# PSUM banks of an attention stage dealt out as four for scores, two for the output and two for the ring, in place of three, two and three

## What was changed

A fourth bank goes to the scores, taken from the ring. Pieces are dealt to the score banks by a count that runs on through the units, since 39 isn't a multiple of 4. In the expert tiles the transposed input uses two banks in turn in place of one, and may run one tile further ahead.

```diff
-        NS = 3
+        NS = 4
         st_ps = [ps[:, n, :] for n in range(NS)]
-        o_ps = ps[:, 3:5].rearrange("p b n -> p (b n)")
-        NR = 3
-        ring = [ps[:, 5 + n, :] for n in range(NR)]
+        o_ps = ps[:, 4:6].rearrange("p b n -> p (b n)")
+        NR = 2
+        ring = [ps[:, 6 + n, :] for n in range(NR)]
...
-        xt_ps, ht_ps, y_ps = (ps[:, 2 + n, 0:D] for n in range(3))
+        xt_ps, ht_ps, y_ps = ps[:, 2:4, 0:D], ps[:, 4, 0:D], ps[:, 5, 0:D]
...
-        cT_ps, s_ps = ps[:, 0:2, 0:D], ps[:, 5:7, 0:D]
+        cT_ps, s_ps = ps[:, 0:2, 0:D], ps[:, 6:8, 0:D]
...
                     pe.wait_ge(exped, u * NP + q - NS + 1)
...
-                    ins = M.matmul(st_ps[q % NS][:, at:at + e - c], kst[j][0:KROWS + MROWS, h, kt * P:(kt + 1) * P],
+                    ins = M.matmul(st_ps[(u * NP + q) % NS][:, at:at + e - c], kst[j][0:KROWS + MROWS, h, kt * P:(kt + 1) * P],
...
-                if not fixed(t) or t >= 1:
-                    pe.wait_ge(fxT_ready, t)
+                if not fixed(t) or t >= 2:
+                    pe.wait_ge(fxT_ready, t - 1)
                 for k in range(KD):
-                    ins = M.transpose(xt_ps[:, k * P:(k + 1) * P], fx[:, j, k * P:(k + 1) * P], ident[:])
+                    ins = M.transpose(xt_ps[:, j % 2, k * P:(k + 1) * P], fx[:, j, k * P:(k + 1) * P], ident[:])
...
-                near = st_ps[q % NS][:, 0:per * e].rearrange("p (h k) -> p h k", h=per)[:, :, 0:w]
+                near = st_ps[(u * NP + q) % NS][:, 0:per * e].rearrange("p (h k) -> p h k", h=per)[:, :, 0:w]
...
-                                     st_ps[q % NS][:, 0:per * (e - c)].rearrange("p (h k) -> p h k", h=per),
+                                     st_ps[(u * NP + q) % NS][:, 0:per * (e - c)].rearrange("p (h k) -> p h k", h=per),
...
-                nc.scalar.copy(fxT[:, j % 2].rearrange("p k s -> p (k s)"), xt_ps).then_inc(fxT_ready, 1)
+                nc.scalar.copy(fxT[:, j % 2].rearrange("p k s -> p (k s)"), xt_ps[:, j % 2, :]).then_inc(fxT_ready, 1)
```

More of the change, by code:

```diff
@@ L633, in phase_c @@
         UPTO = [sum(1 for p in PIECES if p[0] <= kt) for kt in range(T)]
-        assert NP % NS == 0
         NBIAS = [p[3] == 0 for p in PIECES]
```

## The computation

```
xn = layernorm(x)                                  # x: 8 x 1024 x 256, float32
# attention, 16 heads of 16, causal
q, k, v = heads(xn @ Wq), heads(xn @ Wk), heads(xn @ Wv); q, k = rope(q), rope(k)
scores = q @ k.T / sqrt(16) + rel_bias             # bias by distance, constant beyond 113
s = (softmax(causal(scores)) @ v) @ Wo
# mixture of 8 experts, the best 2 of each token
h = sum over its 2 experts of  w * (silu(xn @ gate) * (xn @ up)) @ down
return x + s * silu(h)
```

## Baseline

| | before |
|---|---|
| median of 3 runs | 2036.64 us (2032.73 to 2039.8) |
| profiled execution, its own time | 2034.09 us |
| its span | 2032.3 us |
| PE busy | 1737.0 us (85%) |
| DVE busy | 1494.8 us (74%) |
| ACT busy | 1056.9 us (52%) |
| POOL busy | 893.4 us (44%) |

### One profiled run, no edit

How to read it: one execution, slowest core, us unless ns; L and a number is a source line. 1 busy time by engine, 2 the same in 40 slices (tenths; PEclk the granted TensorE clock), 3 DMA queues, 4 the chain that set the end, 5 groups by cost and what they waited for, 6 DMA issues and landing times.

```text
span 2032.3 us, 34416 instructions
## 1 busy us (share of the span) xinstructions
PE 1737.0 (85%) x10133; PEld 928.2 (46%) x10133; DVE 1494.8 (74%) x4709; ACT 1056.9 (52%) x2307; POOL 893.4 (44%) x886
## 2 busy tenths in 40 slices
PE   4342499999999998999899889989988998998888
PEld 3342256666666444444444444444443444443267
DVE  5555133333356789899989989998998899899756
ACT  1010133333342466666676677667667766676642
POOL 2777500000121266556556655655665566565200
PEclk9555799999999999999999999999999999999889
DMA  5676333332244333363454345344434534353479
GB/s 181 251 268 224 121 105 105 108 108 89 79 100 94 73 75 69 62 101 54 74 91 67 64 84 83 54 95 67 70 59 89 80 57 90 66 77 69 124 229 352
DMA packets 191739, 218.91 MB, mean 108 GB/s; under 512 B 60567, under 2 KB 154010, under 8 KB 189516
## 3 DMA queue, kind: packets, MB, share of 16 engines
q1 hardware_dynamic: 178892, 182.68, 40.3%
q0 software_dynamic: 12672, 34.10, 5.1%
HBM read 95.70 MB, written 76.69 MB: 85 GB/s over the span
## 4 chain that ended last, share of the span: by engine, by line
PE 58%; DVE 18%; ACT 5%; issue 4%; DMA 2%; SPq 1%; DVEq 0%; ACTq 0%
PE c_ps L1024 11%; PE c_ps L976 11%; PE c_ps L963 9%; PE c_ps L924 8%; PE c_ps L942 7%; DVE c_ps L1163 6%; DVE c_ps L1193 6%; PE c_ps L1042 5%; ACT at_prob L1305 5%; DVE c_mp L1168 3%; PE c_ps L1092 2%; DVE c_mp L1163 2%; PE c_ps L932 2%; PE c_ps L1016 1%; PE c_ps L1034 1%
## 5 line engine op out<-in xcount | busy, mean ns | idle before, releaser
L1305 ACT ACTIVATE at_prob<-c_ps 128x512 f32<-128x512 f32 (+2 forms) x1248 | 646.8, 567 | 233.7 <-DVE c_ps L1193 210.1
L1193 DVE TENSOR_TENSOR c_ps<-c_ps,att_bias 128x240 f32<-128x240 f32 (+2 forms) x896 | 381.4, 439 | 111.2 <-PE c_ps L963 99.8
L1163 DVE CUSTOM_DVE_ANT_1 c_ps<-c_ps,att_biasT 128x512 f32<-128x512 f32 x600 | 409.4, 709 | 12.0 <-PE c_ps L942 9.2
L976 PE MATMUL c_ps<-at_prob,c_vst 128*32 128x512 f32 (+3 forms) x3072 | 329.3, 501 | 45.6 <-ACT at_prob L1305 43.9
L963 PE MATMUL c_ps<-at_qst,at_kst 99*128 99x512 bf16 (+3 forms) x1152 | 328.8, 339 | 29.3 <-ACT at_prob L1305 20.2
L942 PE MATMUL c_ps<-at_kst,at_qst 96*128 96x512 bf16 (+3 forms) x1152 | 304.3, 332 | 11.5 <-DVE c_mp L1163 10.7
L1024 PE MATMUL c_ps<-ffn_wgu,ffn_xT 128*128 x544 | 259.6, 600 | 3.1 <-ACT ffn_xT L1346 2.2
L1412 POOL TENSOR_TENSOR c_ra<-c_qkf,att_cos 128x512 f32<-128x512 f32 x64 | 81.4, 1273 | 399.1 <-ACT c_qkf L1279 399.0
L1219 DVE SCALAR_TENSOR_TENSOR ffn_th<-ffn_th,c_ps 128x256 f32<-128x256 f32 x136 | 57.3, 421 | 256.1 <-ACT ffn_th L1352 256.1
L963 PEld LDWEIGHTS c_ps<-at_qst,at_kst 99*128 99x128 bf16 x1152 | 100.9, 98 | 299.2 <-ACT at_prob L1305 166.4
L1168 DVE TENSOR_REDUCE c_mp<-c_ps 128x1 f32<-128x384 f32 (+3 forms) x352 | 217.7, 634 | 0.0
(11 more groups left out here) (146 smaller groups left out, 2417.4 us busy)
## 6 DMA issues: line engine op xcount, KB each, us to landing
at_qst<-c_part SPq DMA_DIRECT2D x144, 128.0 KB, 4.4
at_kst<-c_part SPq DMA_DIRECT2D x144, 128.0 KB, 5.8
ffn_x<-queue_x SPq DMA_DIRECT2D x136, 128.0 KB, 2.0
tiles_y<-ffn_y SPq DMA_DIRECT2D x136, 128.0 KB, 1.7
at_xb<-in_x SPq DMA_DIRECT2D x8, 1024.0 KB, 6.3
xT<-a_xT SPq DMA_DIRECT2D x8, 1024.0 KB, 12.0
att_xT<-xT SPq DMA_DIRECT2D x8, 1024.0 KB, 5.5
gate<-at_z SPq DMA_DIRECT2D x32, 256.0 KB, 2.4
```

What stands on the lines that cost most here:

```text
L976: ins = M.matmul(o_ps[32 * h:32 * h + 32, c0:c1], vst[:, g, kt, h, :], prob[:, (kt * G + h) % PS, c0 - kt * P:c1 - kt * P], start=(kt == 0 ...
L1163: ins = V.tensor_tensor_reduce(out=scores, in0=scores, in1=table, scale=1.0, scalar=LOWEST, op0=ALU.add, op1=ALU.max, accum_out=out[:, h, ...
L1193: V.tensor_tensor(near, near, bias[:, j * G + h:j * G + h + per, 0:w], ALU.add).then_inc(biased, 1)
L1305: nc.scalar.activation(prob[:, at:at + per, c:e], st_ps[q % NS][:, 0:per * (e - c)].rearrange("p (h k) -> p h k", h=per), ACT.Exp).then_in ...
```

## Forecast, written ahead of the run

The prediction took the attention to be bound by how far TensorE can run ahead of VectorE. About 40 us removed at score pieces and some 24 us added at the ring gave net 16 us less: 2021 us, range 1982 to 2060.

## Measured

Change in run time: +12.0%.

The change made the kernel slower by an eighth: 2277.52 us (2275.95 to 2283.21, 4 runs) against 2034.68 us for the kernel before (2032.7 to 2039.8, 4 runs), ratio 1.1204, 95% interval 1.117 to 1.1238.

The account below looks back on a forecast made before the run.

Parts of the forecast that it names:

- strongest way to the other side: Attention: bunched ring items stall TensorE with two banks; 2037 + 47 - 20 = 2064 us; chance of slower by over 0.3%: 0.35.
- VectorE and TensorE are both 90% busy in the attention: Attention: VectorE busy 1088 and TensorE 1085 of 1200 us; what is left is waiting for each other's banks or results.
- The score banks hold TensorE back more than the ring: Attention: score-piece weight loads wait 204 us for an exp; a fourth score bank removes about 40 of VectorE's 80 us.
- The ring's 93 us of waits may double: Attention: with two ring banks, items wait for the item two before; a quarter of the added 93 us, some 24, reaches VectorE.
- The expert tiles stay: Expert tiles: second transposed-input bank frees nothing TensorE waits for; fewer ring banks matter only in the last tiles.

## Afterwards

### Why the prediction was wrong

The prediction was 2021 us, faster by 16 us, with a range of 1982 to 2060 and 2064 for its strongest way to the other side; measured were 2277.52 us, ratio 1.1204. The main cause is the ring bank that was taken away: with the ring at two and the scores left at three banks, that loss alone, the kernel took 2282.88 us, the same as the change to within the runs' spread.

- *VectorE and TensorE are both 90% busy in the attention, so the stage is bound by how far TensorE runs ahead.* Right. VectorE's waits for scores, maxima items and turned output were 99.8 + 11.9 + 9.7 = 121 us before and 253.5 + 31.5 + 37.6 = 323 us after; these 201 us are most of the 242 us by which the span grew.
- *The score banks hold TensorE back more than the ring (204 against 93 us of waits), so a fourth one gives VectorE half of its 80 us.* Wrong, and the first step that failed. A wait of TensorE is a cost only where VectorE runs dry because of it; a TensorE that is ahead waits for an exp and loses nothing. And VectorE's 80 us at score pieces were no sign of too few score banks: before, they lay behind long work of TensorE, 1.03 us of the 3.63 us a unit at one piece behind a transpose and an output product. With four score and three ring banks (a kernel in which the output's halves share a bank and don't accumulate) TensorE's wait for an exp at the score pieces fell from 217.0 to 186.2 us in the whole execution, against its pair with three; but VectorE's idle time in a unit was 3.62 us against 3.65, and the time 0.4 to 0.6% less, 7 to 12 us where 40 were forecast.
- *The ring's 93 us of waits may double, and a quarter of the added time reaches VectorE, 24 us.* Wrong, and the step that cost the forecast its direction. In 1200 us of the attention they became 345 us, which is 3.1 us a unit before and 13.7 after. VectorE's idle time rose by 7.2 us a unit, two thirds of the added 10.6, not a quarter. The prediction held that VectorE still has the item before to work on while TensorE waits. It has, but that is one item of about 0.7 us, while behind the wait TensorE has first to do a projection of 1.4 us, an output product of about 1 us or the turning back of the output, and only then the next score piece. A unit has 4 projections, 2 transposes and 12 output products; in a ring of three a second finished item hid most of them.
- *The strongest way to the other side: bunches of ring items stall TensorE ahead of the pieces behind.* Near to what happened: TensorE stood at ring banks ahead of the pieces behind. But no bunch of three or five is needed, two row-maximum items and a projection are enough. Of its price both factors were too low: the added wait (10.6 us a unit, some 340 us in 32, against 93) and the share that reaches VectorE (two thirds against half).
- *The expert tiles stay.* Right: TensorE is busy 426 of 490 us after, 434 before, and the first score piece starts 4.9 us later, with the last tiles and their ring items behind it.

Where it is lost: with three score banks, two ring banks for the row maxima and one bank for the projections and transposes alone, the kernel took 2179.92 us, 98 us less than the change, and VectorE's idle time at these six items was back at 2.6 us a unit (2.5 before, 6.3 with the change). The other 3.4 us that the change added a unit stayed; they lie behind the output products and at the start of a unit, there in good part as the clock's. Moving the six items ahead of the row maxima with no bank more made it worse, 2315.68 us: the idle time moved to the item behind them. So it is the stock of finished items, that is the number of banks, and not their order.

A second, smaller part is the clock. In each of units 5 to 28 after the change TensorE was granted 1.2 GHz for 6.6 to 11.1 us (0.50 from 1308.3 to 1318.6); before, 17 of these 24 units had none and 7 had 3.4 us. In the change's trace, units with 11.1 us at that level took 48.6 us and those with 6.7 us took 47.65; in the kernel before, units with 3.4 us took 40.5 us and those with none 39.4, on average. By these two rates, 0.22 and 0.33 us for each us, I estimate that 6.7 us cost 1.4 to 2.2 of the 8.1 us a unit. Part of it shows at the start of the unit: in each of these units VectorE idled 1.02 us at the reciprocal of the row sums, behind the eight transposes of the output, which took 1.91 us at 1.2 GHz; in the kernel before they took 1.07 us at 2.4 GHz and VectorE did not idle there. No run changes the clock alone, but one unit shows that the waits cost most by themselves. With two ring banks, the long items first and the output turned back one item earlier, one unit ran at 2.4 GHz throughout and took 46.80 us; such units took 39.3 us in the kernel before (median of 17):

```profile
core 0: us, PE busy (x) PEld busy (x) DVE busy (x) ACT busy (x) POOL busy (x), PEclk, DMA share, GB/s
1077.04:1123.84 46.80, 37.67 (x242) 15.95 (x242) 36.44 (x115) 27.33 (x56) 23.22 (x23) 1.00 0.34 59
```

The Trainium skill, in "Perfetto Trace Analysis", section "Optimization Strategy", says that a gap that repeats on the engine that should be saturated can mean too little PSUM for the next tile. This case agrees: behind the first projection of a unit VectorE idled 1.23 us in each of 24 units with two ring banks, and 0.17 to 0.18 us in each with three.

### What to carry to other kernels

Before a bank moves from one pool to another, look at what the engine that would starve has in stock when its supplier starts its longest step: the stock must last through that step, and a pool whose items are read by one engine can need more banks than one that passes through two. A long wait of a supplier, or a wait put down to a certain line, isn't a shortage of that line's buffers: in an in-order queue the shortage can lie at any step ahead of it. Try the two halves of a trade apart; here one was worth about half a per cent and the other 12%.

### What the runs showed of the hardware

TensorE's granted clock fell in every attention unit of the change, though TensorE was busy 1003 of 1200 us by the profile. A busy share does not tell the clock here: with a bank of their own for the long items TensorE was busy 1079 of 1200 us and the clock 0.88, in the kernel before 1085 us and 0.98. With two banks for the row maxima (five kernels) at least 23 of the 24 units from 5 to 28 had a stretch at 1.2 GHz; with three ring banks (three kernels) 7 to 11 of these 24 had one.

Just ahead of the fall TensorE ran short products and stood for 0.37, 0.73 and 0.50 us between them. The eight transposes behind the fall took 1.91 us at 1.2 GHz. The timeline of the change there:

```profile
1304.88 0.27 PE L947 MATMUL c_ps<-att_ident,c_mx 128*32 128x128 f32 x1 [0.37 <-DVE c_mx L1172]
...
1305.99 0.64 PE L975 MATMUL c_ps<-at_prob,c_vst 128*32 128x256 f32 x8 [0.73 <-ACT at_prob L1304]
...
1307.79 0.43 PE L975 MATMUL c_ps<-at_prob,c_vst 128*32 128x128 f32 x8 [0.50 <-ACT at_prob L1304]
...
1310.45 1.91 PE L984 MATMUL c_ps<-att_ident,at_oT 128*128 128x128 f32 x8
```

The kernel before stood for the same times at the same place of a unit, and kept 2.4 GHz:

```profile
1280.80 0.27 PE L948 MATMUL c_ps<-att_ident,c_mx 128*32 128x128 f32 x1 [0.37 <-DVE c_mx L1173]
...
1281.90 0.64 PE L976 MATMUL c_ps<-at_prob,c_vst 128*32 128x256 f32 x8 [0.73 <-ACT at_prob L1305]
...
1283.70 0.42 PE L976 MATMUL c_ps<-at_prob,c_vst 128*32 128x128 f32 x8 [0.50 <-ACT at_prob L1305]
...
1285.28 1.07 PE L985 MATMUL c_ps<-att_ident,at_oT 128*128 128x128 f32 x8
```

The 8.3 us up to this point, the change and then the kernel before, with the columns of the row above:

```profile
1300.00:1308.30 8.30, 6.62 (x60) 3.20 (x59) 7.26 (x25) 4.09 (x11) 4.17 (x6) 1.00 0.01 3
```

```profile
1275.90:1284.20 8.30, 6.71 (x62) 3.33 (x61) 7.47 (x25) 4.34 (x11) 5.02 (x7) 1.00 0.01 3
1284.20:1289.00 4.80, 3.71 (x20) 1.76 (x19) 4.80 (x26) 2.86 (x5) 3.68 (x4) 1.00 0.44 126
```

So what TensorE did just ahead of the fall does not tell the two kernels apart, and what brings the fall stays open here. The shortage of banks was paid by the waits, and it came with a slower TensorE behind them.
